# Delta rule: 16x16 diagonal inverses by forward substitution on GpSimd, the gate product on GpSimd, new step orders

**Profile.** One profiled execution on the slowest core, in us unless ns is written; L12 is line 12 of the kernel. 1 busy time (PEld: TensorE's weight loads), 2 busy tenths in 40 slices (PEclk: granted clock), 3 DMA queues, 4 the chain that ended last, 5 costly groups with the idle time before them and its releaser, 6 DMA issues.

```text
span 1995.6 us, 65016 instructions
## 1 busy us (share of the span) xinstructions
PE 1895.3 (95%) x27558; PEld 1444.9 (72%) x27558; DVE 1608.0 (81%) x2753; ACT 1291.3 (65%) x2818; POOL 721.8 (36%) x993
## 2 busy tenths in 40 slices
PE   8899999998998899999999999999999999999887
PEld 4633333334788678888888888888888888888766
DVE  6699998982755678988988988888888888888566
ACT  2078888885433457667666766766766676676563
POOL 1234444453323223433433432432433433333233
PEclk9889999999999899999999999999999999999989
DMA  5201212111001111111111111111111011010101
GB/s 177 77 18 32 57 42 58 45 21 30 1 1 42 34 34 48 34 37 43 39 37 37 45 37 37 45 36 37 37 44 37 24 52 42 24 37 26 47 1 42
DMA packets 74190, 79.58 MB, mean 40 GB/s; under 512 B 13296, under 2 KB 60784, under 8 KB 73904
## 3 DMA queue, kind: packets, MB, share of 16 engines
q1 hardware_dynamic: 73904, 75.44, 12.7%
HBM read 66.11 MB, written 8.91 MB: 38 GB/s over the span
## 4 chain that ended last, share of the span: by engine, by line
PE 54%; DVE 7%; ACT 3%; POOL 2%; issue 2%; POOLq 0%; DVEq 0%
PE ps L1525 15%; PE ps L1555 6%; PE ps L1576 4%; PE ps L1601 3%; PE ps L1643 3%; PE ps L1667 3%; PE ps L1661 2%; PE ps L1691 2%; PE ps L1650 2%; POOL d_above L1475 2%; ACT d_ad L1743 2%; PE ps L1673 2%; DVE d_o_g L1912 2%; PE ps L1569 2%; PE ps L1679 1%
## 5 line engine op out<-in xcount | busy, mean ns | idle before, releaser
L1836 DVE SCALAR_TENSOR_TENSOR d_acc<-ps,d_par,d_acc 128x1023 f32<-128x1023 f32 (+2 forms) x288 | 364.1, 1264 | 13.6 <-ACT d_acc L1714 11.6
L601 ACT ACTIVATE a_prob<-ps 128x512 f32<-128x512 f32 (+2 forms) x640 | 309.6, 563 | 98.4 <-PE ps L567 93.2
L623 DVE TENSOR_REDUCE a_mx<-ps 128x2 f32<-128x1024 f32 (+2 forms) x320 | 336.6, 1113 | 34.5 <-PE ps L551 27.2
L1525 PE MATMUL ps<-x1p,d_wh 128*128 128x512 f32 x1024 | 351.2, 424 | 1.6 <-DVE d_acc L1836 1.6
L1714 ACT ACTIVATE d_acc<-ps,d_par 128x512 f32<-128x512 f32 x192 | 149.3, 778 | 130.6 <-PE ps L1525 129.1
L1457 POOL TENSOR_TENSOR d_og_l<-d_o_g,d_og_h 128x512 fp32r<-128x512 f32 x64 | 82.2, 1284 | 345.2 <-ACT d_og_h L1814 345.2
L1525 PE MATMUL ps<-x1p,d_wl 128*128 128x512 f32 x512 | 202.6, 396 | 0.0
L1525 PEld LDWEIGHTS ps<-x1p,d_wh 128*128 128x128 f32 x1024 | 173.3, 191 | 23.6 <-DVE d_acc L1836 2.3
L567 PE MATMUL ps<-q,k 51*128 51x512 bf16 (+2 forms) x640 | 175.6, 365 | 2.2 <-ACT a_prob L601 0.9
L510 POOL TENSOR_SCALAR_AFFINE_SELECT a_prob<-a_prob 128x128 f32<-128x128 f32 (+1 forms) x384 | 125.9, 332 | 124.0 <-ACT a_prob L601 113.4
L581 PE MATMUL ps<-a_prob,a_v 128*32 128x512 f32 (+3 forms) x1536 | 165.0, 502 | 0.4 <-POOL a_prob L510 0.2
(11 more groups left out here) (247 smaller groups left out, 4661.2 us busy)
## 6 DMA issues: line engine op xcount, KB each, us to landing
d_abc<-scratch_alpha SPq DMA_DIRECT2D x32, 512.0 KB, 3.9
d_gb<-scratch_g SPq DMA_DIRECT2D x32, 512.0 KB, 3.8
d_wr<-in_dw SPq DMA_DIRECT2D x16, 512.0 KB, 4.8
scratch_q<-p_parts SPq DMA_DIRECT2D x24, 128.0 KB, 2.4
q<-scratch_q SPq DMA_DIRECT2D x32, 96.0 KB
scratch_y<-a_oT SPq DMA_DIRECT2D x64, 36.0 KB
x_tok<-in_x SPq DMA_DIRECT2D x4, 512.0 KB, 7.2
q<-scratch_q SPq DMA_DIRECT2D x32, 64.0 KB
```

The source lines that it names most:

```text
L601: inc(nc.scalar.activation(prob[:, y % PB, g:g + heads, off:], ps[:, PLACE["st", n, x], 0:heads * w].rearrange("p (h c) -> p h c", c=w), A ...
L623: inc(nc.vector.tensor_reduce(out, ps[:, bank:bank + 2, 0:heads * w].rearrange("p r (h c) -> p r h c", c=w), AX.X, ALU.max, negate=True), ...
L1525: last = nc.tensor.matmul(ps[:, bank, :], wp[g][:, k, i, :], x(part), start=(k == 0 and j == 0), stop=(k == KE - 1 and j == 2))
L1836: inc(nc.vector.scalar_tensor_tensor(acc[i][:, d:T], taps[:, 0:T - d], par[p][:, 4 * i + j:4 * i + j + 1], acc[i][:, d:T], ALU.mult, ALU.a ...
```

**Timings so far.**

- median of three runs: 1997.33 us
- span of the profiled execution: 1995.6 us
- granted TensorE clock, mean: 0.982
- TensorE busy: 1895.3 us (95%)
- VectorE busy: 1608.0 us (81%)
- ScalarE busy: 1291.3 us (65%)
- GpSimd busy: 721.8 us (36%)
- TensorE in the chain that ended last: 54% of the span

**Computes.**

```python
def step(S, inp):
    qt, kt, vt, at, bt = inp
    err = jnp.einsum('bhvk,bhk->bhv', S, kt) - vt
    S = at[..., None, None] * S - bt[..., None, None] * err[..., None] * kt[:, :, None, :]
    o = jnp.einsum('bhvk,bhk->bhv', S, qt)
    return (S, o)
...
q = _silu(_dwconv_causal(x @ Wq, conv_q_w, conv_q_b))   # k and v alike
alpha = jax.nn.sigmoid(x @ Wa + ba)
beta = jax.nn.sigmoid(x @ Wb + bb)
o = _gated_delta(q, k, v, alpha, beta, scale)
o = (o - mu) * jax.lax.rsqrt(var + 1e-05) * ln_w + ln_b
g = jax.nn.sigmoid(x @ Wg).reshape(B, T, H, DV)
o = (o * g).reshape(B, T, H * DV)
return o @ Wo
```

**Patch.** The inverse of a 32x32 block is now put together from the inverses of its two 16x16 diagonal blocks. VectorE's `lanes` transposes the blocks so that a matrix of 16 lies along the free axis of one partition; GpSimd's `solve` does forward substitution, 15 columns, each a product and a subtraction that wait for one another; `columns` and `spread` bring the result back, and two packed passes (`y32`, `z32`) join the halves. `sq`, `qd`, `oc`, their copies, transposes and sums, and GpSimd's masks (`blocks`, `plus_one`) are gone. The gate's "plus one" and its product with the normalised output move from one VectorE operation to two GpSimd operations for each half. All four lists are new.

```diff
-SMALL = 8
+HB, WAYS, STEPS = QB // 2, 4, 3
...
 # ORDER
     "PE": """
-        O.gate.1.1  O.ks.5 O.pw.4 S.qd.1 S.v_turn.0 O.w.5 X.o_turn.1  S.oc.1 O.qs.5 O.pw.5 O.s.5 L.proj.1.0.0 L.proj.1.0.1
-        O.ks.6 S.y64 S.k_turn.0 O.w.6 L.proj.1.1.0 L.proj.1.1.1 O.qs.6 O.s.6 O.pw.6 S.z64 O.ks.7 S.v_turn.1 X.out.0 O.w.7 S.y128 O.qs.7 O.pw.7
-        S.k_turn.1 S.z128 L.proj.2.0.0 L.proj.2.0.1 L.proj.2.1.0 S.w.0 L.pair.0 S.s.0 L.pair.1 L.proj.2.1.1 S.ks.1 L.pair.2 L.pair.3 S.pw.0 S.w.1
-        S.gate.0.0 S.qs.1 S.s.1 S.gate.0.1 S.pw.1 S.ks.2 X.out.1 X.out.2 S.qs.2 S.w.2  L.sq.0 S.s.2 S.pw.2 E.proj.0.0.0 E.proj.0.0.1
-         E.proj.0.1.0 S.ks.3 L.qd.0  S.w.3 X.out.3 E.proj.0.1.1 S.qs.3 S.s.3 S.pw.3 L.oc.0  S.ks.4 S.gate.1.0 O.o_turn.0
-        S.w.4 S.qs.4 L.sq.1 S.s.4""",
+        S.proj.2.0.0 S.proj.2.0.1 S.proj.2.1.0 S.proj.2.1.1 O.z128 S.pair.0 O.w.0 S.pair.1 O.s.0 S.pair.2 O.gate.1.0 O.gate.1.1 O.pw.0 O.ks.1 S.pair.3
+        O.w.1 X.o_turn.0 O.qs.1 O.s.1 O.pw.1 L.proj.0.0.0 O.ks.2 L.proj.0.0.1 O.w.2 O.qs.2 L.proj.0.1.0 O.s.2 L.proj.0.1.1 O.ks.3 O.pw.2 S.v_turn.0
+        O.w.3 X.o_turn.1 O.qs.3 O.s.3 O.pw.3 S.k_turn.0 O.ks.4 O.qs.4 S.gate.0.0 O.w.4 S.gate.0.1 O.s.4 O.pw.4 L.proj.1.0.0 S.k_turn.1 O.ks.5
+        L.proj.1.0.1 O.w.5 O.qs.5 L.proj.1.1.0 O.s.5 O.pw.5 L.proj.1.1.1 O.ks.6 S.y32 O.w.6 O.qs.6 S.z32 O.pw.6 O.s.6 X.out.0 S.v_turn.1 O.ks.7 O.qs.7
+        S.y64 O.w.7 X.out.1 S.z64 X.out.2 O.pw.7 X.out.3 S.y128""",
...
     "DVE": """
...
+        O.s.0 S.pair.2 S.conv.2.1 O.ks.1 S.conv.2.2 X.begin S.pair.3 O.s.1 O.pw.0 O.ks.2 O.pw.1 S.lanes O.s.2 O.ks.3 L.conv.0.0 O.s.3 L.conv.0.1
+        O.ks.4 L.conv.0.2 S.k_turn.0 O.s.4 O.pw.2 O.ks.5 O.pw.3 S.k_turn.1 S.columns O.s.5 O.pw.4 S.turned O.ks.6 L.conv.1.0 S.whole O.s.6 X.out.0
+        O.pw.5 O.ks.7 L.conv.1.1 X.out.1 L.conv.1.2 O.pw.6 X.out.2 O.pw.7 O.stats L.decay X.out.3 L.conv.2.0 L.pair.0 L.pair.1""",
     "POOL": """
-        X.wo X.stats S.blocks S.one L.split X.og.0 S.qg X.og.1 L.scalars""",
+        S.solve.4 O.gate.0 X.og.0 X.o_turn.1 L.split X.og.1 O.gate.1 L.scalars O.stats S.qg O.wo O.o_turn.0 L.solve.0 L.solve.1 L.solve.2 L.solve.3""",
...
 # gpsimd
+        def gate_(n, h):
+            half_gate = gate[n % 2][:, h * HALF:(h + 1) * HALF]
+            W("graw", n, h + 1)
+            inc(nc.gpsimd.tensor_scalar(half_gate, half_gate, 1.0, None, ALU.add), "gate")
+
+        def o_turn(n, j):
+            c = slice(j * HALF, (j + 1) * HALF)
+            W("gate", n, j + 1)
+            W("affine", n, j + 1)
+            inc(nc.gpsimd.tensor_tensor(o_g[n % 2][:, c], o_g[n % 2][:, c], gate[n % 2][:, c], ALU.mult), "gated")
...
+            for i in range(STEPS * j, STEPS * (j + 1)):
+                known, rows = i // WAYS + 1, HB - 1 - i
+                below = lane[:, i + 1:i + 2, i:i + 1]
+                below = bass.AP(below.tensor, below.offset, [[QB * QB, P], [0, known], [HB * QB + HB, 2], [QB, rows]])
+                source, product = (unit, first_term) if i == 0 else (inv, term)
+                if i >= 1:
+                    W("solved", n, 2 * i)
+                inc(nc.gpsimd.tensor_tensor(product[:, 0:known, :, i + 1:], below,
+                                            source[:, 0:known, :, i:i + 1].to_broadcast([P, known, 2, rows]), ALU.mult), "solved")
+                W("solved", n, 2 * i + 1)
+                if i == 0:
+                    inc(nc.gpsimd.tensor_tensor(inv[:], unit[:], first_term[:], ALU.subtract), "solved")
+                else:
+                    rest = inv[:, 0:known, :, i + 1:]
+                    inc(nc.gpsimd.tensor_tensor(rest, rest, term[:, 0:known, :, i + 1:], ALU.subtract), "solved")
...
 # tensor
-                    last = nc.tensor.matmul(one_of(n, r)[:, c, :], lhs(c, r), rhs[r, c, :], start=True, stop=True)
+                    last = nc.tensor.matmul(one_of(n, r)[:, c, 0:HB], lhs[r, c, :], rhs[r, c, 0:HB], start=True, stop=True)
...
+        def y32(n):
...
+            W("spread", n, 2)
+            inc(packed(n, ad, tp[n % 2]), "y32")
+
+        def z32(n):
+            W("ttp", n, 1)
+            W("yh", n, 1)
+            inc(packed(n, ttp[n % 2], yh), "z32")
...
 # vector
+        def lanes(n):
+            W("ad", n, NQ)
+            if n >= 1:
+                W("solved", n - 1, 2 * HB - 2)
+            spread = bass.AP(ad[:].tensor, ad[:].offset, [[TB * QB, P], [1, QB], [QB, TB], [0, WAYS]])
+            inc(nc.vector.transpose(lane[:].rearrange("p t (c w) -> p t c w", w=WAYS), spread), "lane")
+
+        def columns(n):
+            W("solved", n, 2 * HB - 2)
+            if n >= 1:
+                W("spread", n - 1, 2)
+            inc(nc.vector.transpose(cols[:].rearrange("p c (k w) -> p k c w", w=WAYS), inv[:].rearrange("p k b r -> p k (b r)")), "cols")
...
-            inc(nc.vector.scalar_tensor_tensor(o_g[n % 2][:, c], gate[n % 2][:, c], 1.0, o_g[n % 2][:, c], ALU.add, ALU.mult), "gated")
```

More of the change, by code:

```diff
@@ L760, in delta_inputs @@
     rows, cols = np.arange(P)[:, None], np.arange(P)[None, :]
-    r, c = np.arange(P)[:, None] % QB, np.arange(QB)[None, :]
-    small = r // SMALL == c // SMALL
-    minus = [-(small & (c > r)).astype(np.float32), -(~small & (c > r)).astype(np.float32)]
+    half = np.arange(P) % QB // HB
+    column = WAYS * np.arange(HB // WAYS)[None, :] + np.arange(P)[:, None] % WAYS
+    unit = np.broadcast_to((column[:, :, None, None] == np.arange(HB)).astype(np.float32), (P, HB // WAYS, 2, HB))
     return {
@@ L768, in delta_inputs @@
         "c_below": (rows > cols).astype(np.float32),
-        "c_minus": np.stack(minus, 1),
-        "c_eye": (r == c).astype(np.float32),
+        "c_half": np.stack([half == 0, half == 1, -1.0 * half], 1).astype(np.float32),
+        "c_unit": unit,
     }
@@ L1251 @@
+        S.y64 O.w.7 X.out.1 S.z64 X.out.2 O.pw.7 X.out.3 S.y128""",
     "ACT": """
-        O.z64 O.v_turn.1 X.pw.6 X.w.7 O.y128 S.silu.0 X.pw.7 O.z128 S.silu.1 S.tap.2.0 O.w.0 S.tap.2.1 O.pw.0 O.w.1 S.blocks O.gate.0 O.pw.1 O.w.2
-         S.sq.0 X.norm.0 X.norm.1 O.pw.2 L.tap.0.0 O.w.3 L.tap.0.1 S.silu.2 O.pw.3  O.w.4 S.sq.1 X.o_turn.0 O.gate.1 S.v_turn.0
-        O.pw.4 O.w.5 X.o_turn.1 X.og.0 O.pw.5 S.diag L.tap.1.0 O.w.6 S.y64 L.tap.1.1 X.og.1""",
+        O.diag O.y64 X.w.7 O.v_turn.1 O.z64 X.pw.7 S.silu.0 O.y128 S.silu.1 S.tap.2.0 S.tap.2.1 O.z128 O.w.0 X.norm.0 X.norm.1 O.gate.1 O.pw.0 O.w.1
@@ L1255 @@
+        X.o_turn.0 O.pw.1 S.blocks O.w.2 L.tap.0.0 S.silu.2 L.tap.0.1 O.pw.2 O.w.3 S.v_turn.0 O.pw.3 X.o_turn.1 O.w.4 O.pw.4 X.og.0 O.w.5 L.tap.1.0
+        S.spread O.pw.5 L.tap.1.1 S.y32 O.w.6 S.gate.0 X.og.1 O.pw.6""",
     "DVE": """
-        X.o_turn.0  S.oc.1 O.s.5 O.ks.6 X.o_turn.1 O.pw.2 S.k_turn.0 O.pw.3 O.pw.4 O.s.6 L.conv.1.0 O.ks.7 O.pw.5 L.conv.1.1 L.conv.1.2
-        S.k_turn.1 O.pw.6 X.out.0 O.pw.7 L.decay S.s.0 L.pair.0 L.pair.1 S.ks.1 O.stats L.pair.2 L.pair.3 L.conv.2.0 S.s.1 L.conv.2.1 S.ks.2 L.first
@@ L1258 @@
-        L.conv.2.2  X.out.1 S.s.2 L.sq.0 S.pw.0  S.pw.1 S.ks.3 X.out.2 L.qd.0  X.out.3 S.s.3 E.conv.0.0 S.ks.4 L.oc.0
-         E.conv.0.1 S.s.4 L.sq.1 E.conv.0.2 S.ks.5  L.qd.1""",
+        O.s.0 S.pair.2 S.conv.2.1 O.ks.1 S.conv.2.2 X.begin S.pair.3 O.s.1 O.pw.0 O.ks.2 O.pw.1 S.lanes O.s.2 O.ks.3 L.conv.0.0 O.s.3 L.conv.0.1
+        O.ks.4 L.conv.0.2 S.k_turn.0 O.s.4 O.pw.2 O.ks.5 O.pw.3 S.k_turn.1 S.columns O.s.5 O.pw.4 S.turned O.ks.6 L.conv.1.0 S.whole O.s.6 X.out.0
+        O.pw.5 O.ks.7 L.conv.1.1 X.out.1 L.conv.1.2 O.pw.6 X.out.2 O.pw.7 O.stats L.decay X.out.3 L.conv.2.0 L.pair.0 L.pair.1""",
@@ L1290, in delta_heads @@
         t[1] = sb(name + "1", shapes[name])
-    minus, eye = sb("minus", [P, 2, QB]), sb("eye", [P, QB])
+    half, unit = sb("half", [P, 3]), sb("unit", [P, HB // WAYS, 2, HB])
     ln, ln2 = sb("ln", [P, 2]), sb("ln2", [P, 2])
@@ L1296, in delta_heads @@
     ss = two("ss", [P, NS, TB])
-    ad, above, below = sb("ad", [P, TB, QB]), sb("above", [P, 2, TB, QB]), sb("below", [P, 2, TB, QB])
-    tp, ttp, ym = (two(n, [P, TB, QB]) for n in ("tp", "ttp", "ym"))
-    sq = sb("sq", [P, 2, TB, QB])
+    ad, lane = sb("ad", [P, TB, QB]), sb("lane", [P, QB, QB])
+    inv, term, first_term = (sb(n, [P, HB // WAYS, 2, HB]) for n in ("inv", "term", "first_term"))
+    cols, yh = sb("cols", [P, TB, HB]), sb("yh", [P, TB, HB])
+    tp, ttp, ym = two("tp", [P, TB, QB]), two("ttp", [P, TB, QB]), sb("ym", [P, TB, QB])
     ty = sb("ty", [P, TB, 64])
@@ L1322, in delta_heads @@
     for name, count, start in (
-            ("proj", 6, 0), ("gproj", 2, 0), ("pair", 4, 0), ("k_turned", 2, 0), ("v_turned", 2, 0), ("sq", 2, 0), ("qd", 2, 0), ("oc", 2, 0), ("y", 1, 0), ("z", 1, 0), ("y2", 1, 0),
+            ("proj", 6, 0), ("gproj", 2, 0), ("pair", 4, 0), ("k_turned", 2, 0), ("v_turned", 2, 0), ("y32", 1, 0), ("z32", 1, 0), ("y", 1, 0), ("z", 1, 0), ("y2", 1, 0),
             ("z2", 1, 0), ("ks", 7, 0), ("w", 8, 0), ("pw", 8, 16), ("s", 7, 0),
             ("o_turned", 2, 4), ("outp", 4, 8),
```

(114 more changed lines are left out.)

**After the run.** Change in run time: -2.9%.

The kernel takes 1939.56 us (median of 4 runs, 1936.9 to 1941.73) against 1996.55 us before (now the median of 4 runs as well): the ratio is 0.9714, 95% interval 0.9701 to 0.9727, so 2.9% or 57 us faster. The forecast was 1830 us, in a range of 1775 to 1895.

The account below looks back on a forecast made before the run. TensorE's own order was taken to set the 37.86 us lap; its floor falls to about 29 us, but tight handovers leave 32.6: 5.2 us times 32 units is 167 us less, giving 1830 us, range 1775 to 1895.

Parts of the forecast that it names:

- The step that failed: TensorE between pair products and next inversion pass: a wait of 4.76 us per lap, which should mostly go.
- TensorE's floor: TensorE's time for one lap after the change: falls to about 29 us.
- the forecast lap of 32.6: Lap of one unit after the change: 32.6 us expected, against 37.86 before.
- handovers: Long chain between engines within a unit: fits tightly, so the lap is 32.6 us, not 29.
- the removed passes were on the path: TensorE's inversion passes: the 3.4 us less per unit lies all on the path that sets the lap.
- The removed passes, less the two that come back: TensorE: four packed passes (0.68 to 0.75 us each) and two wider (1.03) go, two of 0.7 return: 3.4 us less.
- The solve: GpSimd: 30 dependent small operations, some 980 elements in all, added at about 10 us including handovers.
- The gate's "plus one" and product on GpSimd: Gate work moved from VectorE to GpSimd: adds about 3.7 us there.
- the latency of a unit must fit into one lap: From pair product to last inverse product: 25 to 30 us by estimate, which must fit into one lap.
- The strongest way to end slower: GpSimd's 30 steps cost 0.8 us each, not 0.33: latency grows 14 us, about 2,100 us; slower given 0.06.

**Why the prediction was wrong: a gap in the chain was counted as a stand of TensorE.**

The kernel became 57 us faster (1996.55 to 1939.56) because TensorE, which filled the lap of a unit before, has less to do in it. What it needs went from 38.1 us, the lap before, to 34.0: 34.03 us is the lap, with TensorE 99.6% busy, when in the changed kernel GpSimd's solve is cut to 7 of its 15 columns. The full solve on GpSimd gives 1.87 us of these 4.1 back, so the lap is 35.90 us, and start and end of the pipeline take 12.5 us more.

The step that failed was the first. The prediction said that TensorE stands for 4.76 us a lap between the pair products and the next inversion pass, for ScalarE's copies, GpSimd's mask and VectorE's transpose, and that this wait would mostly go; so TensorE's floor was put at 29 us a lap, and 34.0 were measured. In the chain of the kernel before, the stretch looks like this:

```profile
1265.44 0.42 ACT d_ad L1743
...
1266.91 1.30 POOL d_above L1475
...
1268.24 0.72 DVE d_below L1866
```

but the window of that stretch, and the inversion pass in the timeline of TensorE, show

```profile
1264.25:1269.01 4.76, 4.59 (x35) 4.14 (x34) 4.36 (x7) 3.07 (x9) 3.16 (x4) 1.00 0.00 0
```

```profile
1269.01 0.75 PE L1576 MATMUL ps<-d_below,d_above 32*32 32x32 f32 x64 [0.17 <-DVE d_below L1866]
```

TensorE is busy for 4.59 of the 4.76 us, with other products of its list, and waits 0.17 us for the transpose. With that pass freed of its wait in the kernel before (which leaves out the real first square), the time was 1995.78 us, ratio 1.000 (0.9989 to 1.001). TensorE's busy time over a lap, 37.64 of 37.80 us, which the prediction itself read as "nearly all the time", left no room for a stand of 4.76. The chain of waits goes back through what came last for one instruction; a piece of another engine there says nothing of whether TensorE worked meanwhile.

That the direction came out was in part luck. The prediction's terms, 3.4 and 4.76 us taken from 37.86, give a floor of 29.7 and not 29; and from 29 to the forecast lap of 32.6 it set 3.6 us aside for handovers, of which 1.87 were measured. Without the 4.76 its own terms give a lap of some 37.4 to 38.1 us, next to no gain on 37.86; that there was one comes from smaller handovers and from more TensorE work removed than it said. The 12.5 us at start and end were not forecast at all.

Right was that the removed passes were on the path. In the kernel before, with four of the six inversion passes cut to one eighth and nothing else changed, the time fell by 39 us. That is 1.2 us a lap for about 2.25 us cut (0.49 three times and 0.78 once, from timelines of the two); the chain then ran over VectorE as well, which would explain the rest but was not tested. The whole change also takes load from VectorE, 32.8 to 28.3 us a lap. How much of the 57 us needs this relief, and what the new orders of steps add by themselves, was not tried.

The removed passes, less the two that come back, were sized at 3.4 us; TensorE's need fell by 4.1. The chain of the kernel before shows what may have been left out:

```profile
1200.07 0.68 PE ps L1576 x50
1200.75 0.42 PE ps L1643 x2
...
1204.55 0.23 PE ps L1643 x2
```

The same pair of full-size products (128x128) takes 0.42 us right behind a pass of 32x32 blocks and 0.23 elsewhere, so 0.19 us more. Four passes fewer are thus another 0.8 us, an estimate from these rows, which with 3.4 makes 4.2; no run tested it alone. The Trainium skill, "TensorEngine Tiling (Array Packing)", Key Properties, says that changing the tiling mode drains TensorE; these rows, with their 0.19 us more, agree.

The solve was sized rightly: 10 us were said, and 30 steps took 9.94 us (1203.53 to 1213.47). The gate's "plus one" and product on GpSimd were not: 3.7 us were said, 5.6 measured, as the addition takes 1.50 us on each half and not the 0.57 that the sum left for it. That the latency of a unit must fit into one lap was also right, and it is where part of the gain went. In the changed kernel's chain of waits a loop closes after 35.77 us; of this 17.1 us are TensorE's list from the output products past the pair products; the solve, what is queued behind it on GpSimd and the copies stand in series with that. With the gate's addition and product put back on VectorE, the changed kernel took 1918.35 us, 22 us less; with only the wait of ScalarE's tanh narrowed to its own half of the gate buffer 1925.44 us, 15 us less; with the solve shortened by 5.1 us 1879.38 us, 60 us less. So moving the gate product to GpSimd cost time (0.5 us a lap), and most of the 1.87 us that is given back is the solve's own latency.

The strongest way to end slower, 0.8 us for each of the 30 steps, did not come: a step with its handover took 0.33 us.

**What to carry to other kernels.**

Before a gap in the chain of waits is counted as idle time of an engine, look at that engine's busy time in the same stretch: with TensorE busy for 37.6 of 37.8 us, freeing a wait gave nothing (ratio 1.000), and removing work from it did (39 us). When work moves to an engine with room, ask in which loop its latency lies and what stands behind it in that engine's queue: GpSimd was only 71% filled (25.5 of 35.8 us), and yet half of its solve cost 60 us and the gate product queued behind it 22. Waiting for one half of a buffer, where only that half is rewritten, and not for both was worth 15 us for one changed number.

**What the runs showed of the hardware.**

In this kernel GpSimd and VectorE held each other up in operations with two inputs from SBUF. GpSimd's power of 128x8 took 1.65 us before and 3.63 after, where the new order puts it beside VectorE's scan of 2.31 us. Timelines of GpSimd and of VectorE after:

```profile
1226.22 3.63 POOL L1504 TENSOR_TENSOR d_rs<-d_ve,pow_half 128x8 f32<-128x8 f32 x1
```

```profile
1226.09 2.31 DVE L1854 TENSOR_TENSOR_SCAN d_dec<-d_abc,d_dec 128x1032 f32<-128x1032 f32 x1 [0.59 <-POOL d_dec L1429]
```

The other way round, VectorE's gate product took 1.87 us on average before (2.28 when it began 0.62 us into GpSimd's product of 128x1024, which takes 2.36; 0.67 alone), and 0.70 beside the small steps of the solve, of about 0.25 us each, when it was put back on VectorE in the changed kernel. So in these rows the delay goes with the length of the neighbour's operation, more than with how busy the neighbour is. The Trainium skill, "GPSIMD Engine Reference", Specifications, says that GpSimd shares its SBUF interfaces with VectorE and contends with VectorE instructions that have two SBUF inputs; these numbers agree.

On GpSimd an addition of a constant to 128x512 took 1.50 us, more than a product of two tensors of that size (1.28).

With four packed passes of small products added in a row to the changed kernel, TensorE stood for 2.27 us in the middle of them without a wait that the profile shows (71.2 us over the whole run), and the granted clock was 0.52 for the next 4 us; what held it there was not found.
